# Per-graph PSUM banks in layers 0 to 2, with mask, self term and bias rows built another way

## The diff under test

- Layers 0 to 2 give each graph its own PSUM bank (`y0`, `y1`, `y2`); the residual, its statistics and the wait for it go by graph, and the residuals of layers 1 and 2 stay in PSUM.
- The transposed adjacency isn't changed any more: (1+eps)x is added by four matmuls with a scaled identity in each pair, so the second copy `adjt_kept` isn't loaded.
- The mask comes as one row on one partition. A matmul with a row of ones spreads it over the partitions into bank 3 (`keep_columns`), and VectorE copies the adjacency over a tile of ones where the mask is set (`mask_adjacency`). The score masks come from a row too. GpSimd's `masks`, `adjacency` and `diagonal` go.
- The bias rows are split once, in two fp32r parts on two partitions, and their DMA is the first on ScalarE's queue.
- The negated row maximum moves from VectorE to ScalarE; the shift gets a smaller tile. The warm-up is 10 matmuls in place of 6. The orders of the engines change as shown.

```diff
@@ sync, scalar: loads
-            load_mask(a)
             load_adj(a)
             load_w_split(0, 0, HH)
-            load_mask(b)
             load_adj(b)
             load_w_split(1, HH, split_in)
-            load_adjt_kept(a)
-            load_adjt_kept(b)
...
+            load_bias()
             load_vec()
             load_w0()
-            load_bias()
+            load_mask()
@@ gpsimd: order
             constants()
+            bias_rows()
             zero_edges(a)
+            ones(a)
             layer_parameters()
-            diagonal(a)
+            conv_parameters()
+            ones(b)
+            zero_edges(b)
             rsqrt(0, a, 0)
             rsqrt(0, a, 1)
-            diagonal(b)
             rsqrt(0, b, 0)
             rsqrt(0, b, 1)
-            masks(a)
-            adjacency(a, 0)
+            sum_taps(0, 4)
             rsqrt(1, a, 0)
             rsqrt(1, a, 1)
-            adjacency(a, 1)
-            sum_taps(0, 4)
-            sum_taps(4, 8)
-            masks(b)
-            adjacency(b, 0)
             low_weights(0)
+            sum_taps(4, 8)
             low_weights(1)
             rsqrt(1, b, 0)
             rsqrt(1, b, 1)
-            adjacency(b, 1)
...
@@ scalar
             def exponentials(p, g):
-                act.wait_ge(sem("soft_in"), 2 * p.k + g + 1)
+                at = graph_tiles(g)
+                act.wait_ge(sem("prob"), 2 * p.k + g + 1)
+                act.activation(p.minus_max[:, at], p.row_max[:, at], ACT.Copy, scale=-1.0).then_inc(sem("minus_max"), 1)
+                act.wait_ge(sem("minus_max"), 2 * p.k + g + 1)
@@ vector
+            def bias_in_parts():
+                dve.wait_ge(sem("bias_in"), 16)
...
+                dve.tensor_copy(high, full).then_inc(sem("bias_high"), 1)
...
+                dve.scalar_tensor_tensor(out=bias_parts[:, :, :].rearrange("p k c -> p (k c)"), in0=full,
+                                         scalar=ident[0:BIAS_PARTS, 1:2], in1=high.bitcast(F32),
+                                         op0=ALU.mult, op1=ALU.subtract).then_inc(sem("bias_parts"), 1)
+            def mask_adjacency(p):
+                dve.wait_ge(sem("ones"), p.n)
+                dve.wait_ge(sem(f"adj_in_{p.k}"), 16)
+                dve.wait_ge(sem("keep"), p.n)
+                for g in range(2):
+                    at = graph_tiles(g)
+                    keep = p.bank[:, 3, graph(g)].bitcast(I32).unsqueeze(1)
+                    dve.copy_predicated(p.weights[:, at, :], keep.broadcast_to([P, tiles, nodes]), p.adj[:, at, :])\
+                        .then_inc(sem("adj_m"), 1)
...
-            def residual1(p):
-                dve.wait_ge(sem("y1"), p.n)
-                dve.tensor_tensor(p.z1, p.bank[:, 1, :], p.x1.rearrange("p k c -> p (k c)"), ALU.add)\
+            def residual1(p, g):
+                dve.wait_ge(sem("y1"), 2 * p.k + g + 1)
+                dve.tensor_tensor(p.y1(g), p.y1(g), p.x1[:, graph_tiles(g), :].rearrange("p k c -> p (k c)"), ALU.add)\
                     .then_inc(sem("z1"), 1)
@@ vector: order
-            zero_bias()
-            selecting_rows()
-            bias_in_parts(0, GATE_BIAS, True)
             prelu_parameter()
-            residual0(a)
+            bias_in_parts()
+            mask_rows()
+            scaled_part(a, 0)
+            residual0(a, 0)
             statistics0(a, 0)
+            scaled_part(a, 1)
+            residual0(a, 1)
             statistics0(a, 1)
             norm0(a)
-            shift0(a)
-            residual0(b)
+            shift(0, a)
...
-            residual1(a)
+            mask_adjacency(a)
+            residual1(a, 0)
             statistics1(a, 0)
+            residual1(a, 1)
             statistics1(a, 1)
             norm1(a)
-            shift1(a)
-            bias_in_parts(GATE_BIAS, SUMMED_ROWS, False)
+            shift(1, a)
+            mask_adjacency(b)
+            residual1(b, 0)
+            residual1(b, 1)
             weigh_scores(a, 0)
             weigh_scores(a, 1)
-            residual1(b)
             statistics1(b, 0)
             statistics1(b, 1)
             norm1(b)
+            shift(1, b)
             invert_sums(a)
...
@@ tensor
+                    for t in range(tiles):
+                        k = tiles * g + t
+                        pe.matmul(out, p.x1[:, k, :], p.adjt[:, k, :], start=(t == 0), stop=False, skip_group_check=True)
+                        op = pe.matmul(block_of(out, t), p.x1[:, k, :], self_diag[:, :], start=False,
+                                       stop=(t == tiles - 1), skip_group_check=True)
...
+            def keep_columns(p):
+                if p.k == 0:
+                    pe.wait_ge(sem("keep_row"), 1)
+                pe.wait_ge(sem("h1"), 2 * p.n)
+                pe.matmul(p.bank[:, 3, :], ones_row[:, :], keep_row[:, p.k * cols:(p.k + 1) * cols], start=True, stop=True)\
+                    .then_inc(sem("keep"), 1)
@@ tensor: order
-            layer1_bias(a)
             layer1_nodes(a)
             layer1_hidden(a)
+            layer1_bias(a)
             layer1_out(a)
+            keep_columns(a)
             layer1_nodes(b)
             layer1_hidden(b)
+            layer1_bias(b)
             turn_x2(a)
-            layer1_bias(b)
             queries(a)
             score_masks(a)
             scores(a)
             layer1_out(b)
+            keep_columns(b)
             turn_expo(a, 0)
             turn_expo(a, 1)
             attend(a, 0)
```

More of the change, by code:

```diff
@@ L21 @@
 LOWEST = -3.0e38
-WARM_UP = 6
+WARM_UP = 10
 VEC = ["prelu_a", "eps", "b1_lo", "b1_hi", "b_se", "bn1_g", "bn2_g", "bn1_b", "bn2_b", "bn1_m", "bn2_m", "bn1_v",
@@ L42 @@
 FEATS = 96
+BIAS_PARTS = 2
 W_FULL = {"w0": 0, "w1": 1, "w_att": 3, "w2": 4}
@@ L79, in adjacency_block_kernel @@
     adj_t_d = adj_t.rearrange("k p (s n) -> k p s n", n=nodes)
-    mask_d = mask.rearrange("(k o g) n -> k o (g n)", g=2, o=1)
+    mask_d = mask.rearrange("(o g) n -> o (g n)", o=1)
     out_d = out.rearrange("k p (s c) -> k p s c", c=ch)
+    bias_rows_d = bias_rows.rearrange("(o r) c -> o r c", o=1)
     with ExitStack() as ctx:
@@ L178, in __init__ @@
                 self.hc = own("hc", [P, 2, half + pad, 2])
-                self.diffs = [t.rearrange("p k c -> p (k c)")[:, 0:2 * (half + pad)].rearrange("p (g n) -> p g n", g=2)
-                              for t in (self.x_in[:, :, :], self.unmasked[:, :, :])]
+                x_flat = self.x_in[:, :, :].rearrange("p k c -> p (k c)")
+                self.diffs = [x_flat[:, 0:2 * (half + pad)].rearrange("p (g n) -> p g n", g=2),
+                              own("diff1", [P, 2, half + pad])]
                 self.conv_h = [own(f"conv_h{n}", [P, 2, half + pad], F32R) for n in range(3)]
@@ L194, in __init__, with y0, y1, y2 @@
                 self.y3, self.out = rows_of(slot(3)), rows_of(slot(2))
+            def y0(self, g):
+                return self.bank[:, 1 + 2 * g, 0:nodes]
+            def y1(self, g):
+                return self.bank[:, 1 + g, 0:nodes]
+            def y2(self, g):
+                return self.bank[:, 2 + g, 0:nodes]
             def gate_bank(self, k):
@@ L287, in zero_edges, with bias_rows, ones @@
                 pool.memset(p.hc[:, :, :, :], 0.0).then_inc(sem("zero_edges"), 1)
+            def bias_rows():
+                pool.wait_ge(sem("ident"), 1)
+                pool.tensor_scalar(part_rows[:, :], ident[0:BIAS_PARTS, 1:2].broadcast_to([BIAS_PARTS, P]), 2.0, -1.0,
+                                   ALU.mult, ALU.add).then_inc(sem("rows"), 1)
+                pool.memset(ones_row[:, :], 1.0).then_inc(sem("rows"), 1)
+            def ones(p):
+                pool.memset(p.weights[:, :, :], 1.0).then_inc(sem("ones"), 1)
             def layer_parameters():
@@ L323, in low_weights @@
                                    ALU.subtract).then_inc(sem("w_parts"), 1)
[L325 to L354, removed]
             def rsqrt(n, p, g):
-                pool.wait_ge(sem(f"var{n}"), 2 * p.k + g + 1)
-                pool.tensor_tensor(p.rstd[:, n, graph_tiles(g)], p.var_eps[:, n, graph_tiles(g)],
-                                   minus_half[:, 0:tiles], ALU.pow).then_inc(sem(f"rstd{n}"), 1)
+                at, count = graph_tiles(g), 2 * p.k + g + 1
+                pool.wait_ge(sem(f"var{n}"), count)
+                pool.tensor_tensor(p.rstd[:, n, at], p.var_eps[:, n, at], minus_half[:, 0:tiles], ALU.pow)\
+                    .then_inc(sem(f"rstd{n}"), 1)
             def rsqrt3(p, lo, hi):
@@ L405, in _ @@
             rsqrt(1, b, 1)
-            adjacency(b, 1)
+            low_weights(2)
+            low_weights(3)
+            low_weights(4)
             rsqrt(2, a, 0)
             rsqrt(2, a, 1)
[L409 to L412, removed]
             low_weights(5)
@@ L452, in copy_u0, with positive_part @@
                 act.activation(p.u0[:, graph(g)], p.bank[:, 2 * g, 0:nodes], ACT.Copy).then_inc(sem("u0"), 1)
-            def positive_part(p):
```

(186 more changed lines are left out.)

94 lines of the change are left out of this document (42 added, 52 removed).

## What the kernel has to compute

```
x = layernorm(x + prelu(adj @ (x @ W) + bias))
x = layernorm(x + relu(((1+eps)*x + adj @ x) @ W1 + b1) @ W2 + b2)
s = (x @ W_att) @ x.T * adj;  s = where(mask, s, -1e30)
x = layernorm(x + softmax(s) @ x)
x = layernorm(x + gru(conv-block(x), exp(-dist(x)) * adj @ relu(x @ w_msg.T + b_msg), x))
```

## Baseline

| | us |
|---|---|
| time, median of 3 runs (113.88 to 114.09) | 113.91 |
| span of the profiled execution, slowest core (core 7) | 112.1 |
| spans of the 8 cores in it | 108.5 to 112.1 |
| busy in that span: PE, DVE, POOL, ACT | 87.1, 78.8, 54.5, 49.6 |
| share of the chain of waits: DVE, PE, POOL, DMA | 39%, 33%, 10%, 6% |

### One profiled run, no edit

One profiled execution on the slowest core, in us unless ns is written; L12 is line 12 of the kernel. 1 busy time (PEld: TensorE's weight loads), 2 busy tenths in 40 slices (PEclk: granted clock), 3 DMA queues, 4 the chain that ended last, 5 costly groups with the idle time before them and its releaser, 6 DMA issues.

```text
span 112.1 us, 1470 instructions; the slowest of 8 cores (108.5 to 112.1 us)
## 1 busy us (share of the span) xinstructions
PE 87.1 (78%) x486; PEld 71.1 (63%) x486; DVE 78.8 (70%) x223; ACT 49.6 (44%) x108; POOL 54.5 (49%) x70
## 2 busy tenths in 40 slices
PE   4695595789756995959699869799999999999100
PEld 4462584438413692727399769698999999899000
DVE  5007449966749999898819999749580399788991
ACT  0411033446407657573999452659810332422400
POOL 4304104527999999969899929502600002002221
PEclk9999999999999599999999999999999999999975
DMA  3899999810000000000000000000000000100103
GB/s 85 214 267 313 344 364 387 287 63 3 6 0 0 0 0 3 3 0 0 0 0 6 0 0 0 0 0 6 0 0 0 0 0 3 53 0 0 46 0 93
DMA packets 3182, 7.14 MB, mean 64 GB/s; under 512 B 483, under 2 KB 1251, under 8 KB 3046
## 3 DMA queue, kind: packets, MB, share of 16 engines
q1 hardware_dynamic: 2880, 6.95, 19.0%
q10 hardware_dynamic: 294, 0.09, 0.3%
HBM read 6.51 MB, written 0.52 MB: 63 GB/s over the span
## 4 chain that ended last, share of the span: by engine, by line
DVE 39%; PE 33%; POOL 10%; DMA 6%; issue 6%; ACT 3%; POOLq 1%; DVEq 0%
PE bank L1207 10%; PE bank L1250 8%; DMA bias_raw<-in_bias_rows 6%; POOL rstd L359 5%; DVE bn L724 4%; DVE shift L737 3%; PE bank L1051 3%; PE bank L1037 2%; DVE stats L728 2%; DVE bias_parts L713 2%; DVE bias_rest L712 2%; DVE room L753 2%; DVE bias_rest L714 2%; PE bank L1155 2%; PE bank L1183 2%
## 5 line engine op out<-in xcount | busy, mean ns | idle before, releaser
L1207 PE MATMUL bank<-conv_h,w_hi 128*128 128x256 f32 x52 | 15.1, 291 | 1.4 <-DVE conv_l L822 1.4
L365 POOL TENSOR_TENSOR rstd<-var_eps,minus_half 128x2 f32<-128x2 f32 (+1 forms) x5 | 3.2, 640 | 26.1 <-DVE var_eps L932 26.1
L359 POOL TENSOR_TENSOR rstd<-var_eps,minus_half 128x2 f32<-128x2 f32 x12 | 8.7, 729 | 14.2 <-DVE var_eps L731 14.0
L1207 PE MATMUL bank<-conv_h,w_lo 128*128 128x256 f32 x52 | 14.7, 283 | 0.0
L1207 PE MATMUL bank<-conv_l,w_hi 128*128 128x256 f32 x52 | 14.7, 282 | 0.0
L322 POOL TENSOR_TENSOR w_lo<-w_raw,w_hi 128x384 fp32r<-128x384 f32 (+1 forms) x13 | 12.2, 965 | 1.2 <-ACT w_hi L584 1.2
L1207 PEld LDWEIGHTS bank<-conv_h,w_hi 128*128 128x128 f32 x52 | 9.8, 189 | 1.7 <-DVE conv_l L822 1.6
L1207 PEld LDWEIGHTS bank<-conv_h,w_lo 128*128 128x128 f32 x52 | 9.9, 189 | 0.0
L1207 PEld LDWEIGHTS bank<-conv_l,w_hi 128*128 128x128 f32 x52 | 9.8, 189 | 0.0
L381 POOL TENSOR_TENSOR room<-room 96x512 f32<-96x512 f32 x4 | 5.5, 1377 | 4.9 <-ACT room L536 4.9
L1037 PE MATMUL bank<-bias_parts,part_rows 96*128 96x512 bf16 x14 | 5.6, 402 | 2.6 <-DVE bias_parts L715 2.6
(11 more groups left out here) (147 smaller groups left out, 255.4 us busy)
## 6 DMA issues: line engine op xcount, KB each, us to landing
w_raw<-in_w_split SPq DMA_DIRECT2D x1, 1280.0 KB, 12.8
adjt<-in_adj_t SPq DMA_DIRECT2D x4, 256.0 KB, 6.6
adj<-in_adj SPq DMA_DIRECT2D x2, 512.0 KB, 11.6
adjt_kept<-in_adj_t SPq DMA_DIRECT2D x2, 512.0 KB, 15.3
w_raw<-in_w_split SPq DMA_DIRECT2D x1, 576.0 KB, 13.9
x_in<-in_x SPq DMA_DIRECT2D x2, 256.0 KB, 4.9
mask_in<-in_mask SPq DMA_DIRECT2D x2, 256.0 KB, 11.1
out_x<-room SPq DMA_DIRECT2D x3, 128.0 KB, 1.7
```

The source lines that it names most:

```text
L359: pool.tensor_tensor(p.rstd[:, n, graph_tiles(g)], p.var_eps[:, n, graph_tiles(g)], minus_half[:, 0:tiles], ALU.pow).then_inc(sem(f"rstd{n ...
L1207: op = pe.matmul(out.rearrange("p (g n) -> p g n", g=2), block_of(wp, w), part[which][:, :, k:k + half], start=(at == 0 and n == 0), stop= ...
```

## Forecast, written ahead of the run

Hand-overs were taken to bound the kernel to about 55 us, then a nearly full TensorE. Some 5 us gained by x2 of pair a, mostly lost again, left layer 3 starting about 2.3 us earlier: 111.6 us, range 109.3 to 114.2.

## Timing with the edit

The edit cost 0.72% of the run time.

The changed kernel takes 114.94 us (median of 17 runs, 113.06 to 116.69), the kernel before beside it 113.54 us (17 runs, 112.58 to 114.64). The ratio is 1.0072, 95% interval 1.0037 to 1.0108: slower by 0.7%. The ratio compares undisturbed runs only, so it is not the quotient of the two medians.

A forecast was written before the change was run, and what follows sets the result against it.

The forecast's parts named there:

- that second part: From about 55 us on, where TensorE is nearly full; the prediction claimed the change leaves it alone.
- The term for layer 3: Layer 3 itself was taken as unchanged; the only gain counted was its start, about 2.3 us earlier.
- the terms behind the 2.3: Layer 3's earlier start: pair a's scores weighed about 0.5 us earlier, negated maxima off VectorE (1 us), pair b's residual already done.
- The start: TensorE's wait until 12.48 us for the split bias rows: their DMA first and three steps for five, 2.1 us earlier.
- Another 2 us: Up to x1 of pair a: residual and statistics by graph let the first graph go ahead while the second is multiplied.
- a variance that had waited 2.6 us for it: Layer 1, pair a: first variance there at 28.80, taken up by busy GpSimd at 31.42; these 2.6 us go.
- 2.1 + 2 - 0.3 + 2.6 - (1.5 to 2.5): Up to x2 of pair a: bias rows, split by graph, diagonal's matmuls, GpSimd's wait, less VectorE's mask copies; some 5 us earlier.
- Most of the gain: The some 5 us at x2 of pair a; VectorE's work for pair b first leaves pair a's scores weighed about 0.5 us earlier.
- The way to slower that it named: Mask copies over 2 us each, both in the chain, and TensorE's idle time before the exponentials costing granted clock: about 115 us.

## Afterwards

### Why the prediction was wrong: it had no term for the matmuls that it did not count as changed

The prediction was 111.6 us with a range of 109.3 to 114.2, chance of slower 0.11; the kernel took 114.94 us, 0.7% longer than before.

**The main cause.** The bias rows moved from 96 partitions to 2. A matmul that contracts over 2, 32 or 64 partitions, between matmuls over 128, leaves the weight load behind it exposed: in the trace that load begins together with its own matmul, after 0.25 us of idle time, and one bias matmul with its three gate products goes from 0.76 to 1.15 us. Layer 3 has nine bias matmuls in a stretch where TensorE is the limit on every core, and the stretch from the first distance matmul to the last gate matmul goes from 32.2 to 35.7 us. With the same fp32r values on 96 partitions, 94 of them zero, the stretch takes 32.2 us again and the kernel 110.21 us, ratio 0.9727 to the kernel before. In the kernel before, cutting the bias matmuls to 32 partitions and nothing else gives 34.7 us and ratio 1.0235.

The Trainium skill has a rule that bears on this, in TensorEngine Tiling (Array Packing), Key Properties: "Mode switching requires drain: Changing tiling mode (not just tile) drains the TensorE", with modes of 32, 64 and 128 rows. The runs fit it: 2, 32 and 64 partitions pay, 96 doesn't. That such a switch is what happens here is our reading; the traces show the late loads and not their cause inside the engine. In TensorE: Matmul & The Clock Gate, "Why this matters for your kernels", the Trainium skill says that a single matmul with a contraction of 32 takes the same time as one of 128. Here the bias matmul takes 0.39 us with 32 partitions and with 96, both in bf16, which fits; but its neighbourhood costs 0.28 us more, (34.69 - 32.2) / 9.

**The step that failed.** "The change leaves that second part alone, so it is worth what it lets layer 3 start earlier." The term for layer 3 was put at nothing. `add_bias`, the helper that adds the bias rows, is called by layer 3 in its fullest stretch as well; its operands' shape had changed, and the prediction priced only the steps that prepare them. The missing term is 3.5 us in layer 3, of which 0.6 comes back behind the last gate matmul, and about 0.5 us ahead of the distances. That is 3.4 us together. Measured on the whole kernel it is 3.9 us, (1.0072 - 0.9727) * 113.97, with an interval of about 1 us either way. The forecast missed by 3.1 us (ratio 111.6 / 113.91 = 0.980 against 1.0072), so this one term is larger than the miss. With the bias rows on 96 partitions the change gains 3.1 us where 2.3 was forecast; that this is near is partly luck, as the terms behind the 2.3 were off both ways.

**The start: 2.1 us were to come from the bias rows being ready sooner.** Right: the first bias matmul comes at 8.68 us in place of 10.83, median of the cores.

**Another 2 us were to come from residual and statistics by graph.** Wrong: x1 of pair a moved by 2.3 us in all, so the split by graph gave 0.15. VectorE's order puts the normalization of the first graph behind the residual and statistics of both, and four half-width instructions of 0.48 us take longer than two full ones of 0.75. No run changed this order, so that it is the reason is argued from the rows.

**In layer 1, GpSimd was to take up a variance that had waited 2.6 us for it.** Right as a wait: the variance of 29.40 + 0.17 is taken up at 29.65, where before it lay from 28.80 to 31.42. But the mask copies that VectorE now does first (0.72 us each) and the wait for the spread mask take 1.7 us, from the last product of layer 1's output at 25.09 to the residual at 26.79, and the 2 us by graph had not come. So the scores of pair a started 2.9 us earlier, not 5. The prediction's own terms, 2.1 + 2 - 0.3 + 2.6 - (1.5 to 2.5), add up to 3.9 to 4.9.

**Most of the gain was to be lost behind pair b's mask.** Right in kind: VectorE idles 7.20 us, until the mask of pair b is spread behind layer 1's output of pair b, and weighs pair a's scores 0.1 us later than before (0.5 earlier was forecast). One reading under this step was wrong. It had VectorE, before, take up the scores "at once". In that trace VectorE was still splitting bias rows and took them up only as that ended (core 7):

```profile
39.91 0.59 DVE L715 CAST bias_parts<-bias_rest 32x512 bf16<-32x512 f32 x1
```

By TensorE's (modelled) ends the first graph's scores had been ready for 1.0 to 2.6 us on the eight cores; in the changed kernel they are ready for 5.0 us. Before, the second split of the bias rows held them back, and now the mask of pair b does. Layer 3 starts 1.6 us earlier; 2.3 was forecast. With the bias rows on 96 partitions it is 2.8 us, 53.11 - 50.36.

**The way to slower that it named.** It saw mask copies of over 2 us each, and idle time of TensorE that costs granted clock. The copies took 0.7 us. TensorE's idle time before the exponentials is there (3.72 us on core 3), and every core then has a spell at the lower clock between 38 and 48 us. But the kernel before has such spells as well: between 30 and 52 us they add up to 48 us over its eight cores, and to 41 us in the changed kernel. So it was neither of the two.

### What to carry to other kernels

A matmul's price is also what it does to the loads around it. Operands packed on few partitions look cheaper for the engine that prepares them, and are. But where such a matmul stands in a stream of full-height ones, try it with its partitions filled up with zeros: going from 2 to 96 partitions was worth 3% here (ratio 1.0072 to 0.9727) for two memsets. And when a diff changes the shape of a helper's operands, list every caller and price it there; the full stretch of the bottleneck engine comes first, as little hides a cost in it (0.6 of 3.5 us here).

### What the runs showed of the hardware that was not expected

- Contraction over 2, 32 or 64 partitions among matmuls over 128: 0.28 us more for each in bf16, the same for all three, and 0.39 us in fp32r, measured on 2; over 96: nothing.
- A weight load of 128 columns takes 0.18 us in fp32r and 0.09 us in bf16, on 2 partitions as on 96 (0.19 and 0.10). With 96 partitions, the type costs nothing (the stretch takes 32.24 us in fp32r, 32.20 in bf16); with 2 it costs 0.1 us each.
- A copy_predicated of 128x512 with its mask read from PSUM, broadcast over two blocks, took 0.72 us.
- The granted clock differs from core to core in one execution. On cores 1, 3 and 4 of the changed kernel it fell to the lower level for some time between 15 and 20 us, right as layer 1 of pair a ran, and on the other five it didn't; the product with the adjacency in that layer took 4.5 us on core 3 and 2.9 on core 6.
